# A graph-network and expert kernel: registers and one-hots earlier in the edge loop, the expert loop unrolled, W4 prepared in the edge phase

### What does this kernel compute?

```python
def mish(x): return x * jnp.tanh(jax.nn.softplus(x))
xn = _layernorm(x)
edge_feat = jnp.concatenate([xn[src], xn[dst], edge_attr], axis=-1)     # 20000 x 1088
h = mish(edge_feat @ W1 + b1)                                          # 20000 x 512
messages = mish(h @ W2 + b2)
agg = jax.ops.segment_sum(messages, dst, num_segments=1250)
u = mish(jnp.concatenate([xn, agg], axis=-1) @ W3 + b3)
y = xn + u @ W4 + b4
x = x + layernorm(y) * gamma + beta
t = _layernorm(x)
logits = t @ gate_w.T                                                  # 1250 x 16, top 2
h = silu(einsum('td,efd->tef', t, w1))                                 # per expert, its own tokens
h_mean = einsum('tef,te->ef', h, mask) / maximum(counts, 1)
y_mean = einsum('ef,edf->ed', h_mean, w2)
x = x + einsum('tk,tkd->td', softmax(top_vals), y_mean[top_idx])
```

### What was edited?

In the edge loop the registers with the block numbers are loaded one operation ahead of the additions that use them, and one-hots are made one step earlier into three slots instead of two. VectorE and GpSimd share the low parts of W3 otherwise (four each). W4, gamma and beta are loaded behind the last read of the gather buffers, into their place, and W4 is split by ScalarE and GpSimd at the end of the edge phase. In the node phase the gate's transposes and their split move behind the first tile's transposes. The expert loop becomes a Python loop: four gather buffers instead of two, GpSimd takes the indices directly from `row_i`, and the copies into `row_sl`, the `carrier` additions and the hardware loop fall away.

```diff
@@ edge phase
-        onehot = sb("onehot", [P, 2, 2, NE], F32R)
+        onehot = sb("onehot", [P, OH, 2, NE], F32R)     # OH = 3
-        dve_parts = {PAIRS + 2: (0, 1), PAIRS + 3: (2, 3), PAIRS + 4: (4, 5)}
-        pool_parts = {PAIRS + 3: (7, 6)}
+        dve_parts = {PAIRS + 4: (0,), PAIRS + 5: (1,), PAIRS + 6: (2,), PAIRS + 7: (3,)}
+        pool_parts = {PAIRS + 3: (4, 5, 6, 7)}
@@ sync, behind its loop
+            sp.wait_ge(S["gath_read"], PAIRS)
+            sp.dma_start(w4_raw, T["W4"].rearrange("(k p) n -> p k n", p=P)).then_inc(S["w4_in"], 16)
+            for part, row in ((T["gamma_b"], T["gamma"]), (T["beta_b"], T["beta"])):
+                sp.dma_start(part, row.rearrange("(a n) -> a n", a=1).to_broadcast([P, HID])).then_inc(S["gb_in"], 16)
@@ gpsimd and scalar, behind their loops
+            for q in range(KC):
+                pool.wait_ge(S["w4_hi"], q + 1)
+                nc.gpsimd.tensor_tensor(w4l[:, q, :], w4_raw[:, q, :], f32(w4h[:, q, :]), ALU.subtract).then_inc(S["w4_lo"], 1)
+            act.wait_ge(S["w4_in"], 16)
+            act.wait_ge(S["lin2_ps"], PAIRS)
+            for q in range(KC):
+                nc.scalar.activation(w4h[:, q, :], w4_raw[:, q, :], ACT.Copy).then_inc(S["w4_hi"], 1)
@@ vector
+            def visit_block(p, j):
+                return dve.value_load(block_i[0:1, p * 2 + j:p * 2 + j + 1], min_val=0, max_val=BLOCKS - 1)
+
-            def add_sums(p, j):
-                b = dve.value_load(block_i[0:1, p * 2 + j:p * 2 + j + 1], min_val=0, max_val=BLOCKS - 1)
+            def add_sums(p, j, b):
...
-                    add_sums(o, 1)
+                    add_sums(o, 1, second)
...
-                if visited(m):
-                    if m >= 2:
-                        dve.wait_ge(S["sum_ps"], m - 1)
-                    nc.vector.tensor_tensor(onehot[:, m % 2], ...
+                if visited(f):
+                    if f >= OH:
+                        dve.wait_ge(S["sum_ps"], f - OH + 1)
+                    nc.vector.tensor_tensor(onehot[:, f % OH], ...
...
+                if visited(m):
+                    first = visit_block(m, 0)
                 if exists(p):
                     dve.wait_ge(S["exp1"], p + 1)
                     nc.vector.tensor_scalar(a1, a1, EXP_MAX, 1.0, ALU.min, ALU.add).then_inc(S["inc1"], 1)
                 if visited(m):
-                    add_sums(m, 0)
+                    add_sums(m, 0, first)
                 if exists(r):
                     dve.wait_ge(S["h_hi"], r + 1)
                     nc.vector.tensor_tensor(hTl[:, r % 2], h, f32(hTh[:, r % 2]), ALU.subtract).then_inc(S["h_lo"], 1)
+                if visited(m):
+                    second = visit_block(m, 1)
@@ node phase: sync loads only the gate; scalar and vector
-                    act.wait_ge(S["w4_in"], 16)
-                    for q in range(KC):
-                        nc.scalar.activation(w4h[:, q, :], w_raw[:, q, :], ACT.Copy).then_inc(S["w4_hi"], 1)
+                    act.wait_ge(S["gateT_ps"], 1)
+                    nc.scalar.activation(gateT[:, :, 0, :], ...).then_inc(S["gate_hi"], 1)
-            dve.wait_ge(S["gb_in"], 32)
-                    for q in range(KC):
-                        dve.wait_ge(S["w4_hi"], q + 1)
-                        nc.vector.tensor_tensor(w4l[:, q, :], w_raw[:, q, :], f32(w4h[:, q, :]), ALU.subtract).then_inc(S["w4_lo"], 1)
+                    dve.wait_ge(S["gate_hi"], 1)
+                    nc.vector.tensor_tensor(gateT[:, :, 1, :], ...).then_inc(S["gate_lo"], 1)
@@ expert loop, gpsimd
-                    pool.wait_ge(S["row_ready"], g + 1)
-                    need(pool, S["xgT_ps"], g - 1)
-                    pool.wait_ge(S["carried"], g + 1)
-                    nc.gpsimd.tensor_tensor(carrier[:, 0:1], carrier[:, 1:2], carrier[:, 1:2], ALU.add).then_inc(S["carried"], 1)
-                    pool.indirect_dma_start(out=xg[:, k, :], out_offset=None, in_=xl_scr[:, :],
-                                            in_offset=bass.IndirectOffsetOnAxis(ap=row_sl[:, k, 0:1], axis=0)).then_inc(gathered[k], 16)
+            pool.wait_ge(S["rows_ready"], 1)
+            for t in range(RT):
+                if t >= XG:                              # XG = 4
+                    pool.wait_ge(S["xgT_ps"], t - XG + 1)
+                pool.indirect_dma_start(out=xg[:, t % XG, :], out_offset=None, in_=xl_scr[:, :],
+                                        in_offset=bass.IndirectOffsetOnAxis(ap=row_i[:, t:t + 1], axis=0)).then_inc(gathered[t % XG], 16)
@@ expert loop, vector
-                    need(dve, gathered[k], used * 16)
-                    nc.vector.tensor_copy(row_sl[:, k, :], row_i[:, bass.ds(g, 1)]).then_inc(S["row_ready"], 1)
-                if isinstance(i, int) and c == FIRST + 1:
-                    weights()
+            weights()
+            for t in range(-1, RT + 3):
```

More of the change, by code:

```diff
@@ L32 @@
 RING = 14
+GATHERED = 3
 PAIRS = TILES // 2
@@ L117, in gnn_ffn_kernel @@
         plus_r = sb("plus_r", [2, P], F32R)
+        bias_at = nc.sbuf_base
         bias_r = sb("bias_r", [P, 4, HID], F32R)
@@ L131, in gnn_ffn_kernel @@
         w1l = w3l = sb("w1l_w3l", [P, 2 * KC, HID], F32R, node_ctx)
+        W2h = w4h = sb("W2h_w4h", [P, KC, HID], F32R, node_ctx)
+        W2l = w4l = sb("W2l_w4l", [P, KC, HID], F32R, node_ctx)
         edge_ctx = ExitStack()
-        W2h = sb("W2h", [P, KC, HID], F32R, edge_ctx)
-        W2l = sb("W2l", [P, KC, HID], F32R, edge_ctx)
         Wch = sb("Wch", [P, HID], F32R, edge_ctx)
@@ L142, in gnn_ffn_kernel @@
         prologue(nc, locals())
+        gath_at = (nc.sbuf_top - GATHERED * 2 * HID * 4) // 32 * 32
+        gath = nc.alloc_sbuf_tensor_at("gath", [P, GATHERED, 2, HID], F32, offset=gath_at)
+        staged = gath[:].rearrange("p g j n -> p (g j) n")
+        w4_raw, gamma_b, beta_b = staged[:, 0:KC, :], staged[:, KC, :], staged[:, KC + 1, :]
         edge_phase(nc, locals())
@@ L675, in edge_phase @@
     src_table, dst_table, ea_scr, idx_scr = T["src_table"], T["dst_table"], T["ea_scr"], T["idx_scr"]
-    IN, GA, A2, E2 = 4, 3, 3, 2 * P
+    IN, GA, A2, OH, E2 = 4, GATHERED, 3, 3, 2 * P
     ctx, sems = ExitStack(), []
@@ L692, in edge_phase @@
         ea_sl = over_w3h("ea_sl", [P, IN, 2, 2 * EDIM], 1)
-        gath = sb("gath", [P, GA, 2, HID])
+        gath, w4_raw, w4h, w4l = T["gath"], T["w4_raw"], W2h, W2l
         act2 = sb("act2", [P, A2, 2, HID])
@@ L702, in edge_phase @@
         act1 = over_w3h("act1", [P, 2, KC, E2], KC)
-        onehot = sb("onehot", [P, 2, 2, NE], F32R)
+        onehot = sb("onehot", [P, OH, 2, NE], F32R)
+        assert nc.sbuf_base <= T["gath_at"]
         ps_1 = ctx.enter_context(nc.psum_tensor("ps_1", [P, 2, KC, E2], F32))
@@ L713, in edge_phase @@
         names = ("eaT_ps eaT_hi eaT_lo gath_read lin1_ps exp1 inc1 sq1 ln1 quot1 h_ready h_hi h_lo lin2_ps "
-                 "exp2 inc2 sq2 ln2 quot2 msg_ready msg_hi_ready msg_lo0_ready msg_lo1_ready onehot_ready sum_ps summed w3_in w3_hi w3_lo").split()
+                 "exp2 inc2 sq2 ln2 quot2 msg_ready msg_hi_ready msg_lo0_ready msg_lo1_ready onehot_ready sum_ps summed w3_in w3_hi w3_lo w4_in w4_hi w4_lo gb_in").split()
         S = {n: sem("e_" + n) for n in names}
@@ L759, in _ @@
                     sp.dma_start(w_raw[:], T["W3"].rearrange("(k p) n -> p k n", p=P)).then_inc(S["w3_in"], 16)
+            sp.wait_ge(S["gath_read"], PAIRS)
+            sp.dma_start(w4_raw, T["W4"].rearrange("(k p) n -> p k n", p=P)).then_inc(S["w4_in"], 16)
+            for part, row in ((T["gamma_b"], T["gamma"]), (T["beta_b"], T["beta"])):
+                sp.dma_start(part, row.rearrange("(a n) -> a n", a=1).to_broadcast([P, HID])).then_inc(S["gb_in"], 16)
+            sp.wait_ge(S["gb_in"], 32)
         @block.gpsimd
@@ L858, in _ @@
                                                    op0=ALU.subtract, op1=ALU.mult).then_inc(S["h_ready"], 1)
-                if visited(m):
-                    if m >= 2:
-                        dve.wait_ge(S["sum_ps"], m - 1)
-                    nc.vector.tensor_tensor(onehot[:, m % 2], iota_n[:].unsqueeze(1).to_broadcast([P, 2, NE]),
-                                            dloc[:, 2 * m:2 * m + 2].unsqueeze(2).to_broadcast([P, 2, NE]), ALU.is_equal).then_inc(S["onehot_ready"], 1)
+                if visited(f):
+                    if f >= OH:
+                        dve.wait_ge(S["sum_ps"], f - OH + 1)
+                    nc.vector.tensor_tensor(onehot[:, f % OH], iota_n[:].unsqueeze(1).to_broadcast([P, 2, NE]),
+                                            dloc[:, 2 * f:2 * f + 2].unsqueeze(2).to_broadcast([P, 2, NE]), ALU.is_equal).then_inc(S["onehot_ready"], 1)
                 if exists(m):
@@ L950, in _ @@
                         for lo, part in enumerate((msg_hi, msg_lo)):
-                            ins = nc.tensor.matmul(o[0:NE, j, :], onehot[:, m % 2, j, :], part[:, bass.ds(slots[j], 1), :].rearrange("p a n -> p (a n)"),
```

(125 more changed lines are left out.)

5 lines of the change are left out of this document (removed).

### What did one profiled run look like?

The page is one execution under the profiler, slowest core; times in us unless marked ns, Lnnn a source line. Parts: engine busy times, 40 slices in busy tenths (PEclk is TensorE's granted clock), DMA queues, the critical chain, the costliest instruction groups (busy, mean ns, idle before and its releaser), DMA issues. The chain is left out here.

```text
span 1253.5 us, 19768 instructions
## 1 busy us (share of the span) xinstructions
PE 1084.6 (87%) x5651; PEld 884.2 (71%) x5652; DVE 958.0 (76%) x1678; ACT 837.7 (67%) x1025; POOL 713.5 (57%) x574
## 2 busy tenths in 40 slices
PE   3993999999999999999999999996389985668974
PEld 2772788787778778878777877885267764658862
DVE  6651799898989989989989999998548875733366
ACT  3212889989988998998998988897045441523342
POOL 3246777777777777787877777752111210644420
PEclk9995999999999999999999999998589995779985
DMA  6826666666666666666666666660011112624445
GB/s 167 276 89 153 143 121 130 125 125 125 129 126 122 127 128 121 129 126 123 129 125 126 124 126 129 119 149 1 23 46 42 33 58 82 205 76 127 134 130 179
DMA packets 129763, 148.72 MB, mean 119 GB/s; under 512 B 73253, under 2 KB 81862, under 8 KB 129597
## 3 DMA queue, kind: packets, MB, share of 16 engines
q0 software_dynamic: 39280, 97.61, 36.2%
q1 hardware_dynamic: 90381, 50.03, 15.1%
q10 hardware_dynamic: 16, 0.02, 0.0%
HBM read 137.02 MB, written 15.69 MB: 122 GB/s over the span
## 5 line engine op out<-in xcount | busy, mean ns | idle before, releaser
L907 PE MATMUL ps<-W2h,w1l_w3l 128*128 128x512 f32 x1264 | 426.6, 398 | 0.0
L778 POOL DMA_INDIRECT gath<-dst_table,idx_sl x158 | 265.2, 1679 | 48.6 <-issue 47.1
L771 POOL DMA_INDIRECT gath<-src_table,idx_sl x158 | 207.9, 1316 | 126.1 <-PE ps L902 86.0
L907 PEld LDWEIGHTS ps<-W2h,w1l_w3l 128*128 128x128 f32 x1264 | 227.3, 189 | 38.6
L907 PE MATMUL ps<-W2l,w1l_w3l 128*128 128x512 f32 x632 | 248.2, 393 | 0.0
L845 DVE TENSOR_TENSOR agg<-agg,ps 125x512 f32 x166 | 114.0, 687 | 76.5 <-issue 47.7
L785 POOL TENSOR_TENSOR msg_lo<-act,msg_hi 128x512 fp32r<-128x512 f32 x79 | 144.2, 1825 | 35.3 <-DVE msg_hi L891 35.3
L907 PEld LDWEIGHTS ps<-W2l,w1l_w3l 128*128 128x128 f32 x632 | 119.0, 188 | 27.2
L802 ACT ACTIVATE act<-ps 128x1024 f32<-128x1024 f32 x79 | 81.2, 1027 | 74.8 <-PE ps L939 74.8
L902 PE MATMUL ps<-ident,gath 128*128 128x128 f32 x632 | 99.0, 282 | 34.8 <-DVE agg L845 18.4
L902 PEld LDWEIGHTS ps<-ident,gath 128*128 128x128 f32 x632 | 73.6, 142 | 62.5 <-DVE agg L845 35.3
(11 more groups left out here) (324 smaller groups left out, 2391.7 us busy)
## 6 DMA issues: line engine op xcount, KB each, us to landing
f_w_raw<-in_L_ffn_w_dram SPq DMA_DIRECT2D x32, 512.0 KB, 4.7
ea_sl<-ea_scr SPq DMA_DIRECT2D x158, 64.0 KB, 3.2
ea_scr<-in_edge_attr_dram POOLq DMA_DIRECT2D x1, 5000.0 KB
w_raw<-in_L_gnn_W_dram SPq DMA_DIRECT2D x3, 1024.0 KB, 12.6
gath<-src_table,idx_sl POOLq DMA_INDIRECT x158
gath<-dst_table,idx_sl POOLq DMA_INDIRECT x158, 5.1
x_raw<-in_x_dram SPq DMA_DIRECT2D x5, 448.0 KB
src_table<-tabs SPq DMA_DIRECT2D x10, 224.0 KB
```

The source lines that it names most:

```text
L771: pool.indirect_dma_start(out=gath[:, k, j, :], out_offset=None, in_=src_table[:, :], in_offset=bass.IndirectOffsetOnAxis(ap=idx_sl[:, p % ...
L778: pool.indirect_dma_start(out=gath[:, k, j, :], out_offset=None, in_=dst_table[:, :], in_offset=bass.IndirectOffsetOnAxis(ap=idx_sl[:, p % ...
L907: return nc.tensor.matmul(ps_2[:, p % 2, j, :], part[:, p % 2, d, j * P:(j + 1) * P], weights[:, d, :], start=False, stop=last)
```

### What were the times without the change?

| what | value |
|---|---|
| median of 3 runs | 1254.94 us (1253.52 to 1257.24) |
| profiled execution, its own time | 1255.11 us |
| span of its trace | 1253.5 us |
| mean granted TensorE clock | 0.929 |
| PE busy | 1084.6 us (87%) |
| DVE busy | 958.0 us (76%) |
| ACT busy | 837.7 us (67%) |
| POOL busy | 713.5 us (57%) |

### Faster or slower?

The edit saved 4.6% of the run time.

The changed kernel takes 1197.44 us (median of 4 runs, 1195.04 to 1200.77) against 1254.51 us before: ratio 0.9544, 95% interval 0.9514 to 0.9573. Its profiled execution spans 1199.2 us, 54.3 us less than that of the kernel before.

A forecast was written before the change was run, and what follows sets the result against it. TensorE was taken to set the edge loop's pace, stopping regularly only at the gathered transposes. Savings of 24 + 11 + 2.5 + 10 = 47.5 us gave 1207.5 us, between 1196 and 1222 us.

The forecast's parts named there:

- The edge loop: Steady edge loop: hiding the register load ends the addition before TensorE asks; 24 us saved, 0.34 us in each of 70 pairs.
- ScalarE and VectorE follow: Edge loop: both engines, each busy less than a pair's 9.0 us, keep up with TensorE's shorter pace.
- The feared cost: Edge loop: loads ahead of two increments delay ScalarE's chain 0.5 us per pair; with a stretched tail 1262 us; slower 0.02.
- The tail of the edge phase: Edge phase's tail: early one-hots let additions and sums overlap; about 2.6 us for each of five visits, 11 us off.
- The start of the node phase: Node phase: first catTl no longer waits for beta's transfer, 3.74 us in the row, some 2.5 us on the path.
- Behind the first product: Node phase: the splits of W4 lay beside matmuls, so moving them gives nothing more.
- The expert loop: Expert loop: four buffers and no index copies take nearly all of TensorE's 9.6 us gather waits; 10 us off.

### Why was the prediction right, and the term that it sized too small?

**The main cause.** Of the 57.1 us between the medians, 34 to 35 us come from one register load on VectorE that stood right in front of an addition to `agg`. With only the two register loads moved ahead, the kernel before took 1220.07 us against 1253.74. With only the second of the two put back, the changed kernel took 1232.77 us against 1197.44. In front of the addition the load was exposed: it took 1.05 us there on the mean, and 0.3 us in its new place. So the addition ended late, and TensorE, which sets the pace of the edge loop, stopped at the gathered transposes that need that PSUM bank.

**The edge loop: mechanism right, size too small.** The prediction put the loop's gain at 24 us, from 0.34 us in each of 70 pairs. It measured 35.2 us: a step went from 9.41 to 8.96 us, 0.45 us in each of 78 steps. The prediction had bracketed the saving between the matmuls' idle time (18.4 us, or 0.26 us in each of 70 pairs) and the weight loads' (35.3 us, or 0.50 us) and chosen a value between them. The truth was at the upper end. A matmul record reaches over the start of a stop, because its end is modelled (0.39 us of record at a pace of 0.23 us), so matmul idle time starts late. A weight load's record (0.19 us) is shorter than that pace, and the weight loads' idle time, 35.3 us before and 0.2 us after, matches the gain.

**ScalarE and VectorE follow: right.** VectorE's issue time in front of its additions fell from 47.7 to 0.4 us, and ScalarE's wait for the first layer's product from 54.2 to 20.9 us. The feared cost, that a load ahead of an increment holds up ScalarE's chain, does not show.

**The tail of the edge phase: cause and sum right, the working only in part.** Forecast were 11 us, from about 2.6 us for each of five visits instead of 5.18. The stretch lost 10.0 us. With the one-hots put back where they were, the changed kernel took 1207.58 us and TensorE waited 2.6 to 3.0 us for a one-hot in each of the last four pairs. But only two of the last four steps had taken 5.18 us; the other two took 4.28 us, and four steps at 2.6 us would have saved 8.5 us. They took 2.0 to 3.1 us and saved 8.2 us. Another 1.9 us came from the step ahead of them (9.06 to 7.13 us), which the prediction did not name, and which stayed short with the one-hots put back. That the sum came out within 1 us of the forecast is partly luck.

**The start of the node phase: cause right, reading wrong.** The first catTl, the low part of the transposed inputs, had waited 3.74 us for beta's transfer. The prediction counted 2.5 us of that as saved "since its input arrives 1.2 us before it starts". That reason gives the other part, 1.2 us: only the time between the arrival of the input and the start can be saved. And the input was there earlier than that. It is catTh, which ended at 909.53 + 1.01 = 910.54 us, 1.8 us before catTl started at 912.31 us:

```profile
909.53 1.01 ACT L1120 ACTIVATE catTh<-ps_c 128x1008 fp32r<-128x1008 f32 x1 [2.29 <-PE ps_c L1312]
```

The first W3 product came 1.7 us sooner behind the last sums.

**Behind the first product: nothing, as forecast.** The splits of W4 left the node phase, and the prediction expected nothing more from that. In the two profiles the stretch from the first W3 product to the first expert product even grew, from 197.6 to 199.1 us. That is no loss of the change: the three other traces with the changed node phase have 197.5, 196.6 and 195.6 us, and the kernel before with only its register loads moved has 196.0 us. One part of the spread is TensorE's clock. After the tail, in which TensorE was mostly idle (busy 19.6 of 48 us before), the first W3 products ran at half clock (granted clock 0.50, 1.2 GHz) in both kernels. Between 3.4 and 6.4 us behind the first product the granted clock was 0.89 on the mean before (917 to 920 us) and 0.57 after (871 to 874 us). From the first product to the next tile's transposes it was 5.16 us before and 5.99 us after, and 6.00, 5.68 and 5.01 us in the three other traces. What decides when the clock rises was not looked for.

**The expert loop: cause and sum right, the row not.** Forecast were 10 us from hidden gathers; the loop lost 10.9 us. With two buffers in the unrolled loop the kernel took 1206.33 us, and the loop, from its first product to the mean of the hidden activations, 91.0 us instead of 82.8, so 8.2 us are the buffers' and 2.7 us the rest of the change to the loop. The forecast rested on 9.6 us that the matmuls waited for gathers. Of these 4.6 us are the wait for the gather that starts the loop, which more buffers cannot hide; 4.1 us of it is still there. The matmuls' waits fell by 5.1 us (9.6 to 4.5), the weight loads' by 8.9 us (9.7 to 0.8), and the second is near what the buffers gave. The two sums being nearly equal before made the number come out.

**What it adds up to.** The forecast sum of 47.5 us missed by the edge loop's term (11.2 us too small). The other terms erred by about 1 us each. The median, 1197.44 us, lies near the lower end of the range given, 1196 to 1222 us.

### What carries over to other kernels?

A register load stands in the engine's order like an instruction: put it behind a long operation and some operations ahead of its use, not right in front of the operation that uses it, above all where another engine waits for that operation. The load moved in both ways at once here, so the runs do not tell which of the two matters. To size such a stop on TensorE, take the weight loads' idle time summed over the whole loop, not the matmuls' and not one pair: in the edge loop and in the expert loop it was the sum near what was gained. Before a difference of 1 us between two profiles is explained, look at the same stretch in other executions of the same code. In the tail of a software pipeline, where few operations are left, a small operand made one step earlier into one more slot breaks a chain between two engines.

### What did the runs show of the hardware?

Behind an operation of 0.43 us and right in front of its addition, the register load left 0.58 us of VectorE empty in one pair and 0.71 us in another; in the loop it left about 0.7 us on the mean (47.7 / 69). Behind an operation of 1.2 us, three operations ahead of the addition, none of it shows (0.4 us in the whole loop). The load is not only hidden in its new place, it is shorter: 0.30 us where it had mostly taken 1.05 us. In its old place it began about 0.45 us before the operation of 0.43 us did and ended about 0.2 us after it. With the second load put back it took 1.06 us again. Why it is long there no run shows.

VectorE operations with both inputs in SBUF were up to three times as long while GpSimd worked: in the changed kernel's tail the one-hot took 1.18 us beside GpSimd's split of W4 and 0.41 us once GpSimd was done at 853.9 us (848.15 + 5.78), and the low part of W3 1.16 us and then 0.69 us, while the addition with an input in PSUM kept its 0.68 us:

```profile
848.15 5.78 POOL L804 TENSOR_TENSOR W2l_w4l<-gath,W2h_w4h 128x512 fp32r<-128x512 f32 x4
848.52 1.18 DVE L883 TENSOR_TENSOR onehot<-iota_n,dloc 128x252 fp32r<-128x252 f32 x1
849.62 0.68 DVE L866 TENSOR_TENSOR agg<-agg,ps 125x512 f32 x1
...
855.00 0.41 DVE L883 TENSOR_TENSOR onehot<-iota_n,dloc 128x252 fp32r<-128x252 f32 x1
```

The node phase has the same in single operations. The scaling by gamma took 0.74 us or 1.76 to 1.82 us, long in four of its ten tiles before and in three after, beside GpSimd's addition of beta. In the changed kernel both started within 0.01 us of each other:

```profile
986.00 1.82 DVE L1238 SCALAR_TENSOR_TENSOR y<-y,n_mv,gath 125x512 f32<-125x512 f32 x1
```

```profile
986.01 1.26 POOL L1104 TENSOR_TENSOR x_sl<-x_sl,gath 125x512 f32<-125x512 f32 x1 [9.45 <-DMA x_sl<-in_x_dram]
```

In the same tile of the kernel before VectorE was 0.28 us ahead, kept its 0.74 us, and GpSimd's addition was the longer one:

```profile
1031.18 0.74 DVE L1223 SCALAR_TENSOR_TENSOR y<-y,n_mv,gamma_b 125x512 f32<-125x512 f32 x1
```

```profile
1031.46 1.58 POOL L1083 TENSOR_TENSOR x_sl<-x_sl,beta_b 125x512 f32<-125x512 f32 x1 [9.73 <-DMA x_sl<-in_x_dram]
```

The Trainium skill, "SBUF — State Buffer", section "Who interferes with whom", states that a VectorE instruction with two SBUF inputs contends with a GpSimd instruction that reads SBUF, since its second input comes through the read interface that they share. The trace agrees, with 1.18 against 0.41 us for the one-hot and 1.82 against 0.74 us for the scaling by gamma.
